# Last routing of a two-layer cross-attention and mixture-of-experts kernel: masks by overwriting chosen logits, expert codes on ScalarE, the inverse sum stored with each row, 44 gathered and 20 dense experts

## The chip, the cores and the metric

The kernel runs on one core of a Trainium2 chip. The metric is the device time of one execution in microseconds (us); the time before is 667.13 us, the median of 3 runs (667.10 to 667.65).

## What is computed

`x` and a context `ctx` are 16 tiles of 128 rows of 256 numbers. Four stages each add to the residual `x`, always from a layer-normed copy of it: (1) a decay-masked attention against the context, (2) a layer of 8 large experts of which each row takes 2, (3) a softmax attention over features, (4) a layer of 64 small experts of which each row takes 6, beside one shared expert. The change touches stage 4 alone. Its reference, with N = 2048 rows, C = 256, E = 64, 32 hidden numbers per expert, and a capacity of 128 rows per expert:

```python
shared = silu(g_s) * y_s @ w_shared_down            # y_s, g_s = split(x @ w_shared_up)
scores = sigmoid(x @ w_gate)                        # N x 64
_, topk_idx = top_k(scores, 6)
w = take_along_axis(scores, topk_idx); w = w / w.sum(-1)
pos = (running count of the rows that chose this expert) - 1
valid = pos < 128                                   # later rows of a full expert are dropped
out_r = (silu(g_r) * v_r) @ w_down[e]               # g_r, v_r = split(x_disp[e] @ w_up[e])
x = x + shared + sum over the 6 experts of w * out_r, where valid
```

## The kernel before

The engines are programmed one by one and meet by counted semaphores (`Steps`); nothing is scheduled by a compiler. For stage 4 one Python generator, `plan()` (line 554), fixes one order of named steps. Every engine walks through the same list and emits its own part of each step, so the list is the order of work on every engine's queue. What is not in the list is a pipeline over the 16 tiles ahead of it (`unrolled`), which norms a tile (`p_norm`), turns it on TensorE, splits it into a high and a low part (`p_high`, `p_low`), multiplies it with the gate and the shared weights into 192 columns (`p_gates`), copies those to `lgs` on ScalarE (`p_gate`), and finds the eight largest of the 64 logits and their places on VectorE (`p_max`, `p_find`).

Experts 0 to ND-1 are dense: all 2048 rows go through them, four experts and four tiles at a time. One such dense step is `up` (12 matmuls of 512 columns into two banks, `g` and `v`, `d_up`), a Silu on ScalarE (`d_gate`), `vmul` (Silu times value, `d_inner`), `wmul` (times the row's weight, `d_weigh`, from a tile `wrep` that SP's DMAs spread over the partitions) and `down` (8 matmuls of 256 columns, `d_down`; the first step of each block of four tiles adds 8 for the shared expert). With ND = 24 there are 4 blocks of 6 steps, 24 in all. A block ends with two additions into `x_res` (`d_result`).

The other NS = 40 experts are gathered. POOL fetches the up to 128 chosen rows of expert i by an indirect DMA (`gather1`), TensorE turns them (`sturn`), multiplies them (`sup`), and after a Silu and a product for four experts together (`sinner`, `sspread`) comes the last matmul (`sdown`), whose result VectorE multiplies with the row's weight (`s_weigh`, into a ring `ys1` of four). POOL then adds the rows to one of two accumulators in HBM by an indirect DMA that adds (`scatter1`). The accumulators alternate; each addition waits until the one before it on the same accumulator has landed, and `s_weigh` of expert i waits until scatter i-4 has landed. On POOL's queue the list puts gather i+11 before scatter i, and the gathered tiles have 12 buffers (`NX`), so POOL first issues 12 gathers and from then on alternates scatter and gather. The dense steps are dealt out between the gathered experts in proportion: three are done before (`FIRST`), four are left for the end (`LAST`), 17 lie between.

What decides whom an expert gets is the routing, between the two. `q_mask` makes the 0/1 mask of the six chosen logits of eight tiles by six VectorE instructions (greater or equal to the sixth, less those equal to it but later in the row). `q_place` counts the rows per expert on TensorE (`pos`). `q_weights` forms the sum of the six sigmoids, its inverse, and the shared expert's product; ScalarE then scales all weights of a row by the inverse (`q_scale`), and SP stores them behind the row in HBM (`store_weights`). `q_keys` finds each row's six experts and its place in each; its last instruction writes a one-hot `code` of 48 x NS. `q_codes` turns it into two codes per chosen pair, the tile (8 multiplications) and the partition (one). `q_places` (`hotp`) writes a one-hot of the place, two halves for each half h of the tiles; `q_tables` (`table`) multiplies both on TensorE into the list of rows per expert, and `q_index` (`index`) makes the DMA's indices `idx1`. `q_valid` masks the dense experts' weights by the capacity, `q_turns` (`turn`) turns them on TensorE, ScalarE copies them (`q_keep`), SP stores and spreads them.

At the end SP loads the two accumulators (`fin`), first the odd one (a1), then the even one (a0), which takes also the last expert; VectorE adds them to `x_res` (`z_sum`), and SP stores `out`.

## Time and profile before

| | us |
|---|---|
| median of 3 runs | 667.13 |
| the profiled execution's own time | 668.08 |
| its span, from the first to the last instruction | 666.3 |
| busy PE / DVE / ACT / POOL | 553.8 / 418.8 / 276.9 / 224.4 |
| stage 4 by the trace: tiles' pipeline and routing, first gather, first scatter, last scatter | from 437, 491.3, 512.4, 644.0 |

How to read it: the engines are PE (TensorE's matmuls), PEld (its weight loads), DVE (VectorE), ACT (ScalarE), POOL (GpSimd) and SP with the DMA queues. A busy PE is not PE at its peak, because matmuls overlap: the time that one takes in a row is its latency, and the distance between the starts of two is what it costs. PEclk is the granted TensorE clock as a share of full speed.

### The profile page before, as it was taken

What the parts mean: (1) busy time and instruction counts of PE and PEld (TensorE: products, weight loads), DVE (VectorE), ACT (ScalarE), POOL (GpSimd) and SP (SyncE); (2) the same over time, 40 slices, a digit from 0 to 9 for tenths busy, and PEclk for the clock granted to TensorE, in tenths of its full rate; (3) what the DMA queues carried; (4) which work ended last, traced back from release to release, by engine and by line L of the source; (5) the groups of instructions that cost most, each with busy time, mean ns of one, the idle gap of its engine ahead of it and who ended that gap; (6) DMA issues with size and microseconds to landing.
All of it is one profiled execution on the core that took longest, in us unless ns stands there. A gap on an engine that the chain in (4) does not pass through costs nothing.

```text
span 666.3 us, 10968 instructions
## 1 busy us (share of the span) xinstructions
PE 553.8 (83%) x2894; PEld 452.7 (68%) x2896; DVE 418.8 (63%) x986; ACT 276.9 (42%) x605; POOL 224.4 (34%) x211
## 2 busy tenths in 40 slices
PE   4898677457999999999996068878699999999884
PEld 3787366345888888888884046666587788788663
DVE  2455688675777777777774688769941434443446
ACT  3344345416666566665663047645312122122110
POOL 1114000111444444444432600000034777787530
PEclk9899999656999999999999569979799999999998
DMA  9200399553111111111120990021153565666577
GB/s 273 59 0 0 106 373 355 175 168 112 40 51 52 47 45 55 51 48 47 46 48 1 356 306 1 1 79 49 57 157 96 107 117 116 121 112 122 85 173 254
DMA packets 57169, 74.32 MB, mean 112 GB/s; under 512 B 8622, under 2 KB 42224, under 8 KB 57137
## 3 DMA queue, kind: packets, MB, share of 16 engines
q1 hardware_dynamic: 45168, 52.42, 24.7%
q0 software_dynamic: 11424, 21.12, 14.7%
q10 hardware_dynamic: 544, 0.39, 0.2%
q8 instruction: 16, 0.26, 0.2%
q14 instruction: 17, 0.13, 0.1%
HBM read 52.83 MB, written 21.99 MB: 112 GB/s over the span
## 4 chain that ended last, share of the span: by engine, by line
PE 67%; DVE 16%; issue 5%; DMA 5%; ACT 4%; DVEq 1%; SPq 1%; POOL 0%; ACTq 0%; POOLq 0%
PE bank L1936 10%; PE bank L155 9%; PE bank L157 9%; PE bank L156 9%; PE bank L2049 5%; PE bank L2084 3%; PE bank L1958 2%; PE bank L1927 2%; DMA rows<-in_ctx 2%; PE bank L1793 2%; PE bank L2067 2%; PE bank L1788 2%; PE bank L1900 1%; PE bank L2045 1%; DVE smx L1523 1%
## 5 line engine op out<-in xcount | busy, mean ns | idle before, releaser
L1465 DVE TENSOR_TENSOR wsp_w_lo<-W,wsp_w_hi 128x1024 fp32r<-128x1024 f32 x78 | 95.5, 1225 | 47.5 <-ACT wsp_w_hi L1031 38.9
L852 POOL DMA_INDIRECT xg<-xn_rows,stage_g x39 | 41.0, 1051 | 127.9 <-issue 81.2
L884 POOL DMA_INDIRECT xg<-x_rows,idx x40 | 39.9, 997 | 121.2 <-DVE idx L1675 109.3
L1031 ACT ACTIVATE wsp_w_hi<-W 128x1024 fp32r x78 | 78.7, 1068 | 4.2 <-DVE rt_left L1379 4.2
L894 POOL DMA_INDIRECT acc_rows<-ys,idx x40 | 64.4, 1610 | 38.0 <-DVE ys L1715 21.9
L1936 PE MATMUL bank<-W,hTc 128*128 x312 | 73.8, 379 | 1.3 <-DVE ys L1446 1.3
L155 PE MATMUL bank<-wsp_w_hi,xTc_hi 128*128 128x512 f32 x156 | 72.7, 466 | 2.7 <-DVE xTc_lo L1453 2.7
L1936 PEld LDWEIGHTS bank<-W,hTc 128*128 128x128 f32 x312 | 58.9, 189 | 11.0 <-issue 1.9
L157 PE MATMUL bank<-wsp_w_hi,xTc_lo 128*128 128x512 f32 x156 | 62.1, 398 | 0.0
L156 PE MATMUL bank<-wsp_w_lo,xTc_hi 128*128 128x512 f32 x156 | 61.5, 394 | 0.0
L857 POOL DMA_INDIRECT y_rows<-ys,stage_s x39 | 50.6, 1296 | 25.5 <-DVE ys L1446 15.1
L1013 ACT ACTIVATE sa<-bank 128x512 f32<-128x512 f32 x39 | 23.3, 598 | 73.0 <-PE bank L157 73.0
L1118 ACT ACTIVATE gated<-bank 128x512 f32<-128x512 f32 x24 | 14.3, 597 | 78.0 <-PE bank L157 78.0
L1958 PE MATMUL bank<-xn,ctx 128*128 128x256 f32 x64 | 21.2, 461 | 30.3 <-DVE xn L1516 28.6
L155 PE MATMUL bank<-x,wup_d_hi 128*128 128x512 f32 x96 | 44.1, 460 | 2.0 <-DVE gated L1680 1.6
L2049 PE MATMUL bank<-wdn,hTd 128*128 128x256 f32 x192 | 45.5, 381 | 0.0
L1715 DVE TENSOR_SCALAR ys<-bank,xg 128x256 f32<-128x256 f32 x40 | 19.2, 481 | 40.6 <-PE bank L2084 35.7
L1124 ACT ACTIVATE xgT<-bank 128x256 f32<-128x256 f32 x40 | 15.3, 383 | 65.0 <-PE bank L2058 65.0
L2049 PEld LDWEIGHTS bank<-wdn,hTd 128*128 128x128 f32 x192 | 35.9, 189 | 6.9 <-issue 1.0
L157 PE MATMUL bank<-x,wup_d_lo 128*128 128x512 f32 x96 | 38.5, 401 | 0.0
L1958 PEld LDWEIGHTS bank<-xn,ctx 128*128 128x128 f32 x64 | 12.7, 220 | 38.0 <-issue 24.4
L156 PE MATMUL bank<-x,wup_d_hi 128*128 128x512 f32 x96 | 38.5, 401 | 0.0
(275 smaller groups left out, 1232.2 us busy)
## 6 DMA issues: line engine op xcount, KB each, us to landing
W<-in_L_ffn_w SPq DMA_DIRECT2D x24, 512.0 KB, 9.8
wrep<-wt_rows SPq DMA_DIRECT2D x96, 64.0 KB, 2.6
acc_rows<-zeros SPq DMA_DIRECT2D x2, 2176.0 KB, 11.7
yin<-y_rows SPq DMA_DIRECT2D x4, 1024.0 KB, 9.1
fin<-acc_rows SPq DMA_DIRECT2D x8, 512.0 KB, 6.5
xn_rows<-rows SPq DMA_DIRECT2D x16, 128.0 KB, 4.3
wdn<-in_L_ffn_w_down SPq DMA_DIRECT2D x1, 2048.0 KB, 17.0
x_rows<-xn SPq DMA_DIRECT2D x16, 128.0 KB, 1.7
```

The lines of the kernel that those rows point to most:

```text
L155: pe.matmul(out, lh, rh, start=first, stop=False, **kw)
L156: pe.matmul(out, lh, rl, start=False, stop=False, **kw)
L157: return pe.matmul(out, ll, rh, start=False, stop=last, **kw)
L852: pool.indirect_dma_start(xg[:, u, :], None, xn_rows, bass.IndirectOffsetOnAxis(stage_g[:, u, :].bitcast(U32), 0)).then_inc(e_xg[u], 16)
L857: pool.indirect_dma_start(y_rows, bass.IndirectOffsetOnAxis(stage_s[:, u, :].bitcast(U32), 0), ys[:, u, :], None, bounds_check=B * P * TOP ...
L884: pool.indirect_dma_start(xg1[:, i % NX, :], None, x3_rows, bass.IndirectOffsetOnAxis(idx1[:, i:i + 1].bitcast(U32), 0)).then_inc(s_got[i ...
L894: pool.indirect_dma_start(acc_rows[a], bass.IndirectOffsetOnAxis(idx1[:, i:i + 1].bitcast(U32), 0), ys1[:, i % 4, :], None, compute_op=ALU ...
L1031: act.activation(wsp[n][0][:, u, :], part, ACT.Copy).then_inc(e_whi[n].step("hi"), 1)
L1465: dve.tensor_tensor(wsp[n][1][:, u, :], part, wsp[n][0][:, u, :].bitcast(F32), ALU.subtract).then_inc(e_wlo[n].step("lo"), 1)
L1936: mm = pe.matmul(y_c, hTc[:, u, k, :], w2_part[:, k * D:(k + 1) * D], start=k == 0, stop=k == KI - 1)
L1958: mm = pe.matmul(sc_d[t % 2][:, k, :], ctx2[:, t, k * P:(k + 1) * P], xn2[:, t % 2, :], start=True, stop=True)
L2049: mm = pe.matmul(y_d[j // 2][:, j % 2, :], hTd[:, s % 3, j * P:(j + 1) * P], wdn[:, g, :], start=False, stop=g == GD - 1 and j % 2 == 1, s ...
```

## The change

- `p_find` (the search for the eight places) gives way to `p_gone`: `lgs` has two guard columns with the value 2^127 ahead of the 64 logits, so that the eight largest are the guards and the six chosen; `match_replace` writes the row with these eight overwritten by -2^127 to `mask1`, and `p_mask`, once per eight tiles inside the tiles' pipeline, compares with that mark. `q_mask` is gone.
- ScalarE's copy of the gate's 192 columns becomes two, `lgs` (64) and `shared` (128).
- The weights are no longer scaled on ScalarE. The inverse sum is written as column 65 of `wt1` and stored with columns 1 to 64 behind each row; `s_weigh` multiplies by both scalars in one instruction, and `q_valid` has a second multiplication for the dense weights, and takes over the shared product.
- `q_codes` runs on ScalarE; `q_tables` waits for it there.
- ND = 20: 4 blocks of 5 dense steps, 20 in all, 13 of them between the gathered experts; NS = 44.
- The first part of `plan()` has a new order; SP stores the weights at `sums`.

```diff
+GUARD = 8 - TOP1
+TOP = 2.0 ** 127
+GONE = -2.0 ** 127
-ND = 24
+ND = 20
...
+        yield "sums", 0
+        yield "sums", 1
+        yield "pos", 0
         yield "up", 0
-        yield "mask", 0
-        yield "pos", 0
-        yield "mask", 1
         yield "pos", 1
+        yield "keys", 0
+        yield "codes", 0
         yield "vmul", 0
         yield "up", 1
-        yield "sums", 0
-        yield "sums", 1
-        yield "keys", 0
-        yield "codes", 0
+        yield "keys", 1
+        yield "codes", 1
         yield "hotp", 0
+        yield "hotp", 1
+        yield "vmul", 1
+        yield "up", 2
+        yield "table", 0
         yield "valid", 0
         yield "turn", 0
         yield "turn", 1
         for i in range(NR):
             yield "spread", i
-        yield "vmul", 1
-        yield "up", 2
-        yield "hotp", 1
-        yield "keys", 1
-        yield "table", 0
-        yield "codes", 1
+        yield "hotp", 2
+        yield "vmul", 2
+        yield "hotp", 3
+        yield "up", 3
+        yield "table", 1
+        yield "index", 0
         yield "valid", 1
         yield "turn", 2
         yield "turn", 3
         yield "wmul", 0
-        yield "hotp", 2
-        yield "vmul", 2
-        yield "hotp", 3
-        yield "table", 1
+        yield "down", 0
         yield "wmul", 1
-        yield "index", 0
-        yield "down", 0
-        yield "up", 3
         yield "down", 1
         yield "wmul", 2
         yield "down", 2
...
         def store_weights(h):
-            sp.wait_ge(q_wt.sem, q_wt.at(h, f"w{HB - 1}"))
+            sp.wait_ge(q_act.sem, q_act.at(0, f"sig{h}"))
+            sp.wait_ge(q_w.sem, q_w.at(h, "rsum"))
             sp.dma_start(x3_rows[h * HB * P:(h + 1) * HB * P, D:RW].rearrange("(a p) e -> p a e", p=P),
-                         octet(wt1, h)).then_inc(q_wst[h], 16)
+                         octet(wt1, h)[:, :, 1:E1 + 1]).then_inc(q_wst[h], 16)
...
         def p_gate(t):
             act.wait_ge(p_gs.sem, p_gs.at(t, "gs"))
-            act.activation(lgs[:, t, :], gs_p[t % 2], ACT.Copy).then_inc(p_act.step("copy"), 1)
+            act.activation(lgs[:, t, GUARD:GUARD + E1], gs_p[t % 2][:, 0:E1], ACT.Copy).then_inc(p_act.step("logits"), 1)
+            act.activation(shared[:, t, :], gs_p[t % 2][:, E1:GS], ACT.Copy).then_inc(p_act.step("shared"), 1)
...
+        def q_codes(h):
+            gate = octet(shared, h)[:, :, HS:2 * HS]
+            act.activation(gate, gate, ACT.Silu).then_inc(q_code.step("silu"), 1)
+            act.wait_ge(q_key.sem, q_key.at(h, "hot"))
             for j in range(HB):
-                t = h * HB + j
-                act.activation(wt1[:, t, :], wt1[:, t, :], ACT.Copy, scale=sums[:, 1, t:t + 1]
-                               ).then_inc(q_wt.step(f"w{j}"), 1)
+                n = slice(j * TOP1, (j + 1) * TOP1)
+                act.activation(code[:, h, 0, n, :], code[:, h, 1, n, :], ACT.Copy, scale=float(h * HB + j + 1)
+                               ).then_inc(q_code.step(f"n{j}"), 1)
+            act.wait_ge(q_code.sem, q_code.at(h, f"n{HB - 1}"))
+            act.activation(code[:, h, 1, :, :], code[:, h, 1, :, :], ACT.Copy, scale=spare[:, 1:2]
+                           ).then_inc(q_code.step("t"), 1)
...
+        def p_gone(t):
+
             dve.wait_ge(q_max.sem, q_max.at(t, "top"))
-            dve.max_index(idx8[:, t, :], top8[:, t, :], lgs[:, t, 0:E1]).then_inc(q_find.step("index"), 1)
+            dve.match_replace(mask1[:, t, :], top8[:, t, :], lgs[:, t, :], GONE).then_inc(q_find.step("gone"), 1)
+
+        def p_mask(t):
+            if t % HB == HB - 1:
+                h = t // HB
+                dve.wait_ge(q_find.sem, q_find.at(t, "gone"))
+                dve.tensor_scalar(octet(mask1, h), octet(mask1, h), GONE, None, ALU.is_equal
+                                  ).then_inc(q_top.step("mask"), 1)
...
         def q_valid(h):
             dve.wait_ge(q_pos.sem, q_pos.at(h, "pos"))
-            dve.wait_ge(q_wt.sem, q_wt.at(h, f"w{HB - 1}"))
-            dve.scalar_tensor_tensor(out=octet(hw, h)[:, :, HS:HS + ND], in0=pos_p[h][:, :, 0:ND], scalar=float(CAP1 - CHOSEN),
+            mine(q_w, h, "rsum")
+            part = octet(hw, h)[:, :, HS:HS + ND]
+            dve.scalar_tensor_tensor(out=part, in0=pos_p[h][:, :, 0:ND], scalar=float(CAP1 - CHOSEN),
                                      in1=octet(wt1, h)[:, :, 0:ND], op0=ALU.is_lt, op1=ALU.mult
                                      ).then_inc(q_val.step("valid"), 1)
+            mine(q_val, h, "valid")
+            dve.tensor_tensor(part, part, spread_to(octet(wt1, h)[:, :, E1:E1 + 1], HB, ND), ALU.mult
+                              ).then_inc(q_val.step("scaled"), 1)
+            dve.wait_ge(q_code.sem, q_code.at(h, "silu"))
+            both = octet(shared, h)
+            dve.tensor_tensor(octet(hw, h)[:, :, 0:HS], both[:, :, HS:2 * HS], both[:, :, 0:HS], ALU.mult
+                              ).then_inc(q_hs.step("hs"), 1)
...
-            dve.tensor_scalar(ys1[:, i % 4, :], y_s, xg1[:, i % NX, D + ND + i:D + ND + i + 1], None, ALU.mult
-                              ).then_inc(s_ys.step("y"), 1)
+            row_w, row_sum = D + ND + i - 1, D + E1 - 1
+            dve.tensor_scalar(ys1[:, i % 4, :], y_s, xg1[:, i % NX, row_w:row_w + 1], xg1[:, i % NX, row_sum:row_sum + 1],
+                              ALU.mult, ALU.mult).then_inc(s_ys.step("y"), 1)
...
+        dve.memset(lgs[:, :, 0:GUARD], TOP).then_inc(p_top.step("guard"), 1)
-        unrolled(B, (0, p_norm), (1, p_low), (4, p_max), (5, p_find))
+        unrolled(B, (0, p_norm), (1, p_low), (4, p_max), (5, p_gone), (6, p_mask))
```

## Rows read from the trace of the kernel before

**Rows 1.** A stretch: its us, busy of PE, PEld, DVE, ACT, POOL; PEclk; DMA share; GB/s.

```profile
543.49:612.05 68.56, 67.90 (x355) 55.49 (x354) 26.74 (x50) 14.43 (x34) 52.76 (x40) 1.00 0.62 120
```

**Rows 2.** Timeline of POOL: start, length, line, what, [idle before <-releaser].

```profile
512.36 1.59 POOL L894 DMA_INDIRECT acc_rows<-ys,idx  x1 [6.29 <-DVE ys L1715]
...
560.71 1.87 POOL L894 DMA_INDIRECT acc_rows<-ys,idx  x1 [0.30 <-issue]
...
566.07 0.99 POOL L884 DMA_INDIRECT xg<-x_rows,idx  x1 [0.30 <-issue]
...
576.92 1.59 POOL L894 DMA_INDIRECT acc_rows<-ys,idx  x1 [0.31 <-issue]
...
625.25 1.55 POOL L894 DMA_INDIRECT acc_rows<-ys,idx  x1 [1.06 <-DMA acc_rows<-ys,idx]
...
629.92 1.55 POOL L894 DMA_INDIRECT acc_rows<-ys,idx  x1 [1.12 <-DMA acc_rows<-ys,idx]
...
637.59 1.74 POOL L894 DMA_INDIRECT acc_rows<-ys,idx  x1 [1.15 <-DMA acc_rows<-ys,idx]
```

**Rows 3.** Timeline of PE: the last matmuls of three dense steps in that loop.

```profile
546.44 1.89 PE L2049 MATMUL bank<-wdn,hTd 128*128 128x256 f32 x8
...
553.73 1.89 PE L2049 MATMUL bank<-wdn,hTd 128*128 128x256 f32 x8
...
561.93 1.89 PE L2049 MATMUL bank<-wdn,hTd 128*128 128x256 f32 x8
```

**Rows 4.** Timeline of DVE: the `wmul` of one dense step.

```profile
560.42 0.69 DVE L1687 TENSOR_TENSOR hTd<-gated,wrep 128x512 f32<-128x512 f32 x1
```

**Rows 5.** The chain that ended last, through the routing: start, length, engine, what.

```profile
457.80 0.59 DVE least L1585
...
463.43 0.68 DVE gated L1680
...
465.92 0.41 DVE key L1617
...
467.96 2.08 DVE code L1636
470.06 1.15 DVE code L1644 x8
...
484.61 0.46 PE bank L2013 x4
...
486.44 3.08 PE bank L2021 x48
489.52 1.92 PE bank L2045 x8
491.44 1.92 PE bank L2049 x8
496.12 3.45 PE bank L2049 x16
502.31 1.73 PE bank L2049 x8
```

**Rows 6.** Groups by line in stage 4: shapes, count, busy us, mean ns.

```profile
L1661 DVE TENSOR_TENSOR hotp<-place,rt_b_irep 128x3072 bf16<-128x3072 bf16 x4 | 7.0, 1753 | 0.1
L1576 DVE FIND_INDEX8 idx<-top,lgs 128x8 uint32<-128x64 f32 x16 | 3.5, 219 | 0.0
```

**Rows 7.** Timeline of ACT and DVE: sigmoids, scaled copies, the indices' last instruction.

```profile
457.12 1.15 ACT L1094 ACTIVATE wt<-lgs 128x512 f32<-128x512 f32 x2
...
469.87 2.49 ACT L1106 ACTIVATE wt<-wt,sums 128x64 f32<-128x64 f32 x10
...
490.31 0.18 DVE L1675 TENSOR_SCALAR idx<-found 128x40 int32<-128x40 f32 x1
```

**Rows 8.** Busy time by stretch, columns as in rows 1: the granted clock in the routing.

```profile
470.00:472.00 2.00, 0.00 (x0) 0.00 (x0) 1.93 (x11) 2.00 (x9) 0.00 (x0) 1.00 0.24 65
...
480.00:481.00 1.00, 1.00 (x4) 0.66 (x3) 0.97 (x7) 0.00 (x0) 0.00 (x0) 0.50 0.43 143
```

More of the change, by code:

```diff
@@ L495, in build @@
     p_gs = Steps(a_proj, "gs", B)
-    p_act = Steps(a_kept, "copy", B)
-    q_act = Steps(a_q, "sig0 sig1 eight0 eight1 silu0 silu1")
+    p_act = Steps(a_kept, "logits shared", B)
+    p_top = Steps(mo_rs[2], "guard")
+    q_act = Steps(a_q, "sig0 sig1 six0 six1")
     tiles8 = [str(j) for j in range(HB)]
     q_max = Steps(g_mx, "top", B)
-    q_find = Steps(g_rs, "index", B)
-    q_top = Steps(a_ln, "sixth least same later drop mask", 2)
-    q_w = Steps(a_gate, "sum rsum hs", 2)
-    q_wt = Steps(q_act, " ".join("w" + j for j in tiles8), 2)
+    q_find = Steps(g_rs, "gone", B)
+    q_top = Steps(a_ln, "mask", 2)
+    q_w = Steps(a_gate, "sum rsum", 2)
+    q_hs = Steps(q_w, "hs", 2)
+    q_code = Steps(q_act, "silu " + " ".join("n" + j for j in tiles8) + " t", 2)
     q_pos = Steps(a_sc, "pos", 2)
-    q_key = Steps(b_mask, " ".join(["key", *("k" + j for j in tiles8), "part whole place hot", *("n" + j for j in tiles8), "t"]), 2)
-    q_val = Steps(f_stat, "valid", 2)
+    q_key = Steps(b_mask, " ".join(["key", *("k" + j for j in tiles8), "part whole place hot"]), 2)
+    q_val = Steps(f_stat, "valid scaled", 2)
     q_hotp = Steps(w1_lo, " ".join(f"hotp{j}" for j in range(HOTS)), 2)
@@ L750, in _ @@
         for what, i in plan():
-            if what == "keys":
+            if what == "sums":
                 store_weights(i)
@@ L1137, in _ @@
                 q_keep(i)
-            elif what == "sums":
-                q_scale(i)
+            elif what == "codes":
+                q_codes(i)
             elif what == "sturn":
@@ new lines, in p_max @@
+            if t == 0:
+                mine(p_top, 0, "guard")
+            dve.wait_ge(p_act.sem, p_act.at(t, "logits"))
+            dve.max(top8[:, t, :], lgs[:, t, :]).then_inc(q_max.step("top"), 1)
+        def p_gone(t):
+            dve.wait_ge(q_max.sem, q_max.at(t, "top"))
+            dve.match_replace(mask1[:, t, :], top8[:, t, :], lgs[:, t, :], GONE).then_inc(q_find.step("gone"), 1)
[5 more added lines that the diff above has]
+                                  ).then_inc(q_top.step("mask"), 1)
@@ L1595, in q_weights @@
         def q_weights(h):
-            dve.wait_ge(q_act.sem, q_act.at(0, f"eight{h}"))
-            dve.tensor_reduce(octet(sums[:, 0], h), octet(sig8, h)[:, :, 0:TOP1], X, ALU.add).then_inc(q_w.step("sum"), 1)
+            dve.wait_ge(q_act.sem, q_act.at(0, f"six{h}"))
+            dve.tensor_reduce(octet(sums, h), octet(sig6, h), X, ALU.add).then_inc(q_w.step("sum"), 1)
             mine(q_w, h, "sum")
-            dve.reciprocal(octet(sums[:, 1], h), octet(sums[:, 0], h)).then_inc(q_w.step("rsum"), 1)
@@ L1600, in q_weights @@
-            dve.wait_ge(q_act.sem, q_act.at(0, f"silu{h}"))
-            shared = octet(lgs, h)[:, :, E1:GS]
-            dve.tensor_tensor(octet(hw, h)[:, :, 0:HS], shared[:, :, HS:2 * HS], shared[:, :, 0:HS], ALU.mult
-                              ).then_inc(q_w.step("hs"), 1)
+            dve.reciprocal(octet(wt1, h)[:, :, E1], octet(sums, h)).then_inc(q_w.step("rsum"), 1)
         def q_valid(h):
             dve.wait_ge(q_pos.sem, q_pos.at(h, "pos"))
-            dve.wait_ge(q_wt.sem, q_wt.at(h, f"w{HB - 1}"))
@@ L1638, in q_keys @@
                               ).then_inc(q_key.step("hot"), 1)
-        def q_codes(h):
-            mine(q_key, h, "hot")
-            for j in range(HB):
-                n = slice(j * TOP1, (j + 1) * TOP1)
-                dve.tensor_scalar(code[:, h, 0, n, :], code[:, h, 1, n, :], float(h * HB + j + 1), None, ALU.mult
-                                  ).then_inc(q_key.step(f"n{j}"), 1)
-            mine(q_key, h, f"n{HB - 1}")
-            dve.tensor_scalar(code[:, h, 1, :, :], code[:, h, 1, :, :], spare[:, 1:2], None, ALU.mult
-                              ).then_inc(q_key.step("t"), 1)
         def q_places(hj):
@@ L1726, in _ @@
         after(dve, g_o, w1_lo)
-        unrolled(B, (0, p_norm), (1, p_low), (4, p_max), (5, p_find))
+        dve.memset(lgs[:, :, 0:GUARD], TOP).then_inc(p_top.step("guard"), 1)
+        unrolled(B, (0, p_norm), (1, p_low), (4, p_max), (5, p_gone), (6, p_mask))
         after(dve, p_const)
         for what, i in plan():
-            if what == "mask":
-                q_mask(i)
-            elif what == "sums":
+            if what == "sums":
                 q_weights(i)
@@ L1737, in _ @@
                 q_keys(i)
-            elif what == "codes":
-                q_codes(i)
             elif what == "hotp":
@@ L1988, in p_gates @@
             if t >= 2:
-                pe.wait_ge(p_act.sem, p_act.at(t - 2, "copy"))
+                pe.wait_ge(p_act.sem, p_act.at(t - 2, "shared"))
             for k in range(KD):
@@ L2016, in q_tables @@
         def q_tables(h):
[L2017 removed]
+            pe.wait_ge(q_code.sem, q_code.at(h, "t"))
             for j in range(HOTS):
```

65 lines of the change are left out of this document (19 added, 46 removed).

## The prediction

> **What bounds the kernel now.** I read the page first (PE is busiest), then the chain of waits, then busy time by stretch, then POOL's timeline, because only stage 4 changes and it has three parts with different limits.
>
> In the tiles' pipeline and the routing, until the first gathered tile is turned at 504.0 (the end of the last row of [rows 5]), VectorE is never idle for long: the chain goes through its masks (457.80 to 463.4), its keys and its codes, and TensorE waits; from 470 to 472 it does nothing [rows 8]. Then come the gathered experts. There PE looks like the bound: 67.90 us busy of 68.56 [rows 1]. But POOL's timeline shows a second limit as near. A scatter takes 1.59, a gather 0.99, and 0.30 lies ahead of each [rows 2]: 3.18 per expert, and the five from 560.71 to 576.92 took 16.21, 3.24 each, POOL waiting for nothing. TensorE's side: from the end of one dense step to the next is 7.29 with two experts (546.44 to 553.73) and 8.20 with three (553.73 to 561.93) [rows 3]. Two and a half experts thus cost PE 7.75, 3.10 each, and the blocks' ends come on top. The two limits lie within a few per cent; together they made 68.56 for 20 experts, 3.43 each [rows 1]. Behind the last gather the limit changes: a scatter waits for the landing of the one before it on its accumulator, 4.67 for two (625.25 to 629.92, released by the DMA) [rows 2]. From the last but one scatter (637.59) to the end of the span, 666.3, there are 28.7 us of loads, additions and stores.
>
> **The change, part by part: the routing.** I follow the new order and compare the time at which the first gathered tile can be turned.
>
> Match and marks: the 16 searches of 0.219 each [rows 6] become 16 overwritings, which the trace does not show; the guard columns and the first half's comparison come on top, the last tile's logits are copied a little earlier. Lower bound -0.3 (the smaller copy); upper +2.2 (each overwriting half as long again, 1.8, and 0.4 for the rest). The nearest row is the search itself, the same pass over the same columns: I take +0.5. ScalarE's split copy adds about 0.25 per tile (a 64-wide copy's distance is 2.49 / 10 [rows 7]) and hides in its wait for the turned tile. What goes is the mask chain, 5.6 us.
>
> The sigmoids began at 457.12 and take 1.15 [rows 7]; with 0.5 of delay, 0.25 for the first short sigmoid and 0.7 for two sums with inverse (four operations like the 0.18 in [rows 7]) `keys 0` starts at 459.7. From there, in order of the list:
> - `keys 0`: 465.92 to 470.06 was 4.14 [rows 5]; `code` and `key` grow by 44/40: 4.4, to 464.1. `vmul 0` 0.68, to 464.8. `keys 1` 4.4, to 469.2. `hotp 0`, `hotp 1` 1.75 each [rows 6], to 472.7. `vmul 1`, to 473.4.
> - On PE the value half of `up 2` (an `up` is 2.74, from 499.57 to 502.31 [rows 5]) 1.37, to 474.8; `table 0` 3.08, to 477.9; two turns 1.83 (484.61 to 486.44), to 479.7; `up 3` 2.74, to 482.4, while VectorE does `hotp 2`, `vmul 2`, `hotp 3`; `table 1` 3.08, to 485.5.
> - `index` 0.97 (489.52 to 490.49 [rows 5, 7]), to 486.5; `valid 1`, three instructions of at most 0.68, 1.4, to 487.9; two turns 1.83, to 489.7; `down 0` with the shared expert 3.84, `down 1` and `down 2` 3.45, `up 4` 2.74, `down 3` 1.73: 501.5.
>
> Before, the same point was 504.0: **2.5 us earlier**. The whole gain is `up 3`, now ahead of the tables; the 5.6 us of masks are eaten because both keys now precede the first table.
>
> Codes on ScalarE: two 512-wide sigmoids take 1.15 and a 64-wide scaled copy 0.249 [rows 7], so a copy costs 0.249 and 0.73 us per further thousand columns. Eight of 264 columns are 3.2, the last of 2112 is 1.7: 4.9 us per half, against VectorE's 1.15 and 0.7 [rows 5]. Codes 0 run from 464.1 to 469.0 and `table 0` starts at 474.8: cover 5.8. Behind them on ScalarE queue the Silus of `up 1` (done by 470, `vmul 1` at 472.7) and of `up 2` (behind codes 1, done by 476, `vmul 2` at 478: cover 2). I cost the move at nothing. The ScalarE page of the Trainium skill ("ScalarE: Activation LUTs", section "Rules for kernel authors") speaks against it: multiplications belong on VectorE, up to about three times faster in bf16. The rows agree in kind; by that rule, were the codes on the path, the sum would be 3.0 us longer per late half, and this is a rival below.
>
> Weights: 16 scaled copies leave ScalarE (0.249 each), one broadcast multiplication per half joins VectorE (inside the 1.4). The store of the weights moves ahead of everything on SP's queue, waits for the second sum only, and leaves before the turned weights need SP. `s_weigh`'s second scalar reads the same row: 0, at most 0.05 per expert in POOL's cover.
>
> **The experts.** Four dense steps go, four gathered experts come. A third expert cost PE 0.91 (8.20 less 7.29), by other neighbours up to 1.3; take 1.2, so a dense step is about 4.8. PE loses 4 x 4.8 less 4 x 1.2, 14.4 us. A dense step now stands behind every three experts: 8.3 on PE against 9.6 on POOL. So POOL limits the loop, and its part grows: 32 scatters that alternate with gathers instead of 28, and 10 more up to the last but one. The first lies at 512.36 - 2.5 = 509.9 (its distance from the first turn is the same work). Then 32 x 3.23 = 103.4, to 613.3: 3.23 is the floor of 3.18 and a share of the stretched ones (1.87 at 560.71, beside a `wmul` at 560.42 [rows 2, 4]). Then 10 x 2.335 = 23.3, to 636.6. Before it was 637.59: **1.0 us earlier**. The rest follows as before: the last scatter waits for that one's landing, the loads of `fin` for both, and PE, with as many dense steps left as before, can start them 2 us earlier (expert 43's weighing needs scatter 39's landing, 629.6 and 4).
>
> Upstream, loads and splits of 20 instead of 24 dense experts get shorter beside the loads of stage 2's result: 0.
>
> **Sum.** The profiled execution's own time is 668.08, 0.95 above the median. 668.08 - 1.0 = 667.1; against the median **666.1**. Within 0.2% (1.33 us) this kernel's measurement can't tell a change from none.
>
> **Rivals.**
> 1. The scatters' tail gets quicker: with a POOL that is behind, a scatter may find its predecessor landed. At POOL's own 1.55 + 0.30 the ten take 18.5 instead of 23.3: 661.3. For: in [rows 2] the wait is only 1.1 of each second. Against: the landing has no reason to change.
> 2. PE is the only bound and POOL follows: 14.4 and 2.5 less, 650.2. For it speaks the busy share in [rows 1], PE 99% against POOL 77%. The Trainium skill ("Perfetto Trace Analysis", section "Identifying the Most-Contended Engine") says to optimize the engine of highest occupancy first; it names weight loads as TensorE's measure, 81% here, still above POOL. Against: 3.24 per expert with POOL waiting for nothing [rows 2].
> 3. Slower: TensorE's clock falls in the routing. Before, PE stood still from 470 to 472 and then ran at 1.2 GHz, 0.50 of the clock, still so at 480 to 481 [rows 8], but `table 0` came after that. Now PE waits in two pieces (about 467 to 469 and 471 to 473) just before the value half of `up 2`, `table 0`, the turns and `up 3`, all on the path. If the clock falls before 475, some 7 us of path work (an estimate from the time between these two rows) run at half speed, 3.5 us more: 669.6. Against: the pauses are shorter, with half an `up` between.
> 4. Slower: POOL starves as before. At the 3.43 of [rows 1] instead of 3.23 the 32 take 6.4 more, 672.5; half of it is likelier, 669.3. It decides where a block's end (3 us more on PE) falls on a PE with no lead. Against: PE gains 1.3 us on POOL in each round.
> 5. The codes come late in one half, 3.0 more: 669.1. Against: the covers.
>
> **How the numbers follow.** Forecast 0.52, with its own range 664.0 to 668.3 (the floor 3.18 gives -1.6; the match bounds -0.8 and +1.7). Rival 1 0.14, rival 2 0.04, rival 3 0.17, rival 4 0.10, rival 5 0.03. The range reaches to rival 1 and past 3 and 5: 661.0 to 670.5. Faster by over 0.2%: 0.21 of the forecast's 0.52, rivals 1 and 2: 0.39. Same: 0.24 of the forecast, 0.05 of weak forms of 3 and 4: 0.29. Slower: 0.07, and what is left of 3, 4 and 5: 0.32.
>
> **What would show it.** First turn near 501.5 and first scatter near 509.9; POOL's scatters 3.2 apart with 0.30 ahead of each from the first on; PE with gaps of about 1.3 us a round, its busy share in the loop below 90%; last but one scatter near 636.6; clock 1.00 between 470 and 490; codes on ScalarE ended 5 us before `table 0`. The forecast is wrong if POOL has idle time in the loop, if the tables are reached after 476, or if the tail is not 2.3 a scatter.

## The result and the profile after

The changed kernel is slower: 674.85 us, median of 4 runs (673.31 to 677.7), against 667.12 before, a ratio of 1.0123 with an interval of 1.0088 to 1.0157. The forecast was 666.1, in a range up to 670.5. The profiled execution took 673.31, its span 671.4 (before 668.08 and 666.3).

The routing first. TensorE's timeline of the changed kernel: start, duration, engine, line, operation, tiles, shape and count, and in brackets how long it stood idle before and what released it. L158 is a matmul of `up`, L2011 the tables, L2003 the turned weights, L2035 and L2039 the downs, L2048 the first turned tile of a gathered expert.

```profile
468.09 0.50 PE L158 MATMUL bank<-x,wup_d_hi 128*128 128x512 f32 x1 [2.06 <-ACT gated L1122]
...
471.77 0.79 PE L158 MATMUL bank<-x,wup_d_hi 128*128 128x512 f32 x1 [1.96 <-DVE gated L1671]
472.37 0.63 PE L159 MATMUL bank<-x,wup_d_hi 128*128 128x512 f32 x1
...
474.50 3.50 PE L2011 MATMUL bank<-code,hotp 128*128 128x88 bf16 x48
...
482.40 3.30 PE L2011 MATMUL bank<-code,hotp 128*128 128x88 bf16 x48
487.99 0.61 PE L2003 MATMUL bank<-ident,hw 128*84 128x128 f32 x4 [2.29 <-DVE hw L1606]
489.37 0.61 PE L2003 MATMUL bank<-ident,hw 128*84 128x128 f32 x4 [0.78 <-ACT hwT L1115]
489.91 3.71 PE L2035 MATMUL bank<-wsd_raw,hwT 64*128 64x256 f32 x8
493.55 7.05 PE L2039 MATMUL bank<-wdn,hTd 128*128 128x256 f32 x24
500.25 0.58 PE L158 MATMUL bank<-x,wup_d_hi 128*128 128x512 f32 x1
...
504.90 0.38 PE L2048 MATMUL bank<-ident,xg 128*128 128x128 f32 x2
```

TensorE stands still three times for about 2 us, 2.06, 1.96 and 2.29. Behind the second pause the matmuls of `up 2` start 0.43 apart and last 0.63; elsewhere they start 0.23 apart and last 0.39. Behind the third, downs 0 to 2 take from 489.91 to 500.25, 10.3 us. The view by stretches shows why: its columns are the stretch and its length, then the busy time and count of TensorE, its weight loads, VectorE, ScalarE and POOL, then the granted clock, the DMA share and GB/s.

```profile
465.00:470.00 5.00, 2.75 (x11) 1.56 (x9) 4.93 (x6) 4.97 (x10) 0.00 (x0) 0.95 0.00 0
470.00:475.00 5.00, 3.23 (x13) 2.32 (x14) 2.89 (x5) 3.60 (x6) 0.00 (x0) 0.50 0.01 3
...
480.00:485.00 5.00, 5.00 (x52) 4.38 (x51) 0.56 (x1) 1.06 (x2) 0.00 (x0) 1.00 0.41 102
485.00:490.00 5.00, 1.94 (x20) 1.43 (x19) 4.12 (x11) 0.59 (x1) 2.17 (x2) 1.00 0.65 144
490.00:495.00 5.00, 5.00 (x12) 3.50 (x13) 0.29 (x1) 0.59 (x1) 3.78 (x5) 0.50 0.64 180
495.00:500.00 5.00, 5.00 (x20) 4.26 (x19) 0.69 (x1) 0.00 (x0) 3.78 (x5) 0.82 0.82 251
```

Twice the clock is 0.50, 1.2 GHz instead of 2.4: behind the first two pauses and behind the third. The same happened once in the kernel before [rows 8]: all twelve matmuls of `up 2` ran 0.43 apart there, on the path, ahead of `table 0`. Its rows of TensorE (`up 2`, `table 0`, `table 1`, the first down) and, last, of VectorE (a one-hot):

```profile
476.11 0.78 PE L155 MATMUL bank<-x,wup_d_hi 128*128 128x512 f32 x1
...
481.32 3.29 PE L2021 MATMUL bank<-code,hotp 128*128 128x80 bf16 x48
...
486.27 3.24 PE L2021 MATMUL bank<-code,hotp 128*128 128x80 bf16 x48
489.45 1.99 PE L2045 MATMUL bank<-wsd_raw,hwT 64*128 64x256 f32 x8
...
485.37 1.75 DVE L1661 TENSOR_TENSOR hotp<-place,rt_b_irep 128x3072 bf16<-128x3072 bf16 x1
```

But little of it showed: VectorE, hardly idle until then, ended the last one-hot at 487.12, and the second half of `table 1` needs that. By an estimate from these rows a faster `up 2` would have brought the end of `table 1` forward by at most some 0.7 us (487.12 and half of the table's 3.2, instead of 489.45).

Next POOL's timeline, which answers to [rows 2]: L893 is a scatter, L883 a gather.

```profile
513.44 1.59 POOL L893 DMA_INDIRECT acc_rows<-ys,idx  x1 [10.43 <-DVE ys L1707]
...
615.52 0.98 POOL L883 DMA_INDIRECT xg<-x_rows,idx  x1 [0.30 <-issue]
616.81 1.59 POOL L893 DMA_INDIRECT acc_rows<-ys,idx  x1 [0.30 <-issue]
...
640.33 1.65 POOL L893 DMA_INDIRECT acc_rows<-ys,idx  x1 [1.04 <-DMA acc_rows<-ys,idx]
```

From the first scatter, 513.44, to the one 32 later, 616.81, are 103.37 us, 3.23 each, with 0.30 ahead of each but one (0.70); ten more take 23.5. This is the forecast's loop, only 3.5 us late. From the last but one scatter to the end of the span are 31.1 us (before 28.7). TensorE's timeline of that end (L2074 is a gathered expert's down):

```profile
618.23 0.67 PE L2074 MATMUL bank<-wdn,hTz 128*128 128x256 f32 x2 [2.00 <-DVE ys L1707]
621.32 1.22 PE L2074 MATMUL bank<-wdn,hTz 128*128 128x256 f32 x2 [1.81 <-DVE ys L1707]
...
624.04 0.63 PE L159 MATMUL bank<-x,wup_d_hi 128*128 128x512 f32 x1
...
637.42 1.22 PE L2074 MATMUL bank<-wdn,hTz 128*128 128x256 f32 x2 [0.64 <-DVE ys L1707]
...
659.10 3.73 PE L2039 MATMUL bank<-wdn,hTd 128*128 128x256 f32 x16
```

Here TensorE waits for `ys`, the weighing of the expert before. At 618 and 621 the weighing itself waits for a scatter's landing, as the chain of waits has it (start, duration, what):

```profile
616.81 3.81 DMA acc_rows<-ys,idx
620.72 0.56 DVE ys L1707
```

From 632 on it is only the weighing, 0.64 to 0.73 us each time. Behind the waits a gathered down takes 1.22 instead of 0.70, and the dense steps at 622 and 638 run at half speed. The last down starts at 659.10 (before 654.00), and by the chain that ended last the rest follows it.

### The profile page after: what moved, and what is told of

It is laid out like the page before. It is cut to its first block, busy times and chain, and to the rows that moved or that the text cites. A ratio compares the mean times of both kernels' runs of the same rounds, so it can differ in the third digit from the quotient of the medians.

```text
span 671.4 us, 10872 instructions
## 1 busy us (share of the span) xinstructions
PE 551.5 (82%) x2848; PEld 447.6 (67%) x2849; DVE 411.3 (61%) x959; ACT 282.1 (42%) x625; POOL 234.3 (35%) x219
## 4 chain that ended last, share of the span: by engine, by line
PE 61%; DVE 14%; issue 9%; DMA 5%; POOL 5%; ACT 4%; DVEq 1%; SPq 0%; ACTq 0%; POOLq 0%
PE bank L1925 10%; PE bank L158 8%; PE bank L160 8%; PE bank L159 8%; PE bank L2039 3%; PE bank L1947 2%; PE bank L1916 2%; POOL xg L883 2%; PE bank L2074 2%; DMA rows<-in_ctx 2%; POOL acc_rows L893 2%; PE bank L1782 2%; PE bank L1777 2%; PE bank L2035 1%; DMA acc_rows<-ys,idx 1%
## 5 line engine op out<-in xcount | busy, mean ns | idle before, releaser
L883 POOL DMA_INDIRECT xg<-x_rows,idx x44 | 44.3, 1007 | 119.5 <-DVE idx L1666 106.4
L893 POOL DMA_INDIRECT acc_rows<-ys,idx x44 | 70.2, 1595 | 31.6 <-DVE ys L1707 16.0
L158 PE MATMUL bank<-wsp_w_hi,xTc_hi 128*128 128x512 f32 x156 | 72.5, 465 | 2.7 <-DVE xTc_lo L1457 2.7
L1707 DVE TENSOR_SCALAR ys<-bank,xg 128x256 f32<-128x256 f32 x44 | 23.8, 542 | 43.5 <-PE bank L2074 30.9
L1128 ACT ACTIVATE xgT<-bank 128x256 f32<-128x256 f32 x44 | 16.9, 383 | 68.1 <-PE bank L2048 68.1
L158 PE MATMUL bank<-x,wup_d_hi 128*128 128x512 f32 x80 | 39.4, 492 | 4.8 <-DVE gated L1671 2.7
L2074 PE MATMUL bank<-wdn,hTz 128*128 128x256 f32 x88 | 31.7, 444 | 12.1 <-DVE ys L1707 11.5
L1122 ACT ACTIVATE gated<-bank 128x512 f32<-128x512 f32 x20 | 11.9, 595 | 67.4 <-PE bank L160 67.4
L2039 PE MATMUL bank<-wdn,hTd 128*128 128x256 f32 x160 | 39.4, 394 | 0.0
L2039 PEld LDWEIGHTS bank<-wdn,hTd 128*128 128x128 f32 x160 | 31.0, 197 | 6.7 <-issue 1.3
L158 PEld LDWEIGHTS bank<-wsp_w_hi,xTc_hi 128*128 128x128 f32 x156 | 29.9, 192 | 7.5 <-DVE xTc_lo L1457 3.1
```

Of the source, the lines that this page charges most:

```text
L158: pe.matmul(out, lh, rh, start=first, stop=False, **kw)
L883: pool.indirect_dma_start(xg1[:, i % NX, :], None, x3_rows, bass.IndirectOffsetOnAxis(idx1[:, i:i + 1].bitcast(U32), 0)).then_inc(s_got[i ...
L893: pool.indirect_dma_start(acc_rows[a], bass.IndirectOffsetOnAxis(idx1[:, i:i + 1].bitcast(U32), 0), ys1[:, i % 4, :], None, compute_op=ALU ...
L2039: mm = pe.matmul(y_d[j // 2][:, j % 2, :], hTd[:, s % 3, j * P:(j + 1) * P], wdn[:, g, :], start=False, stop=g == GD - 1 and j % 2 == 1, s ...
L2074: pe.matmul(y_s, hTz[:, q % 2, i % Q, :], wdn[:, GD + q, :], start=True, stop=True).then_inc(s_dn.step("y"), 1)
```

## The experiments

Each was timed in five rounds beside the kernel before, whose median there was 666.81 us for runs 1 to 4, 666.99 for 5 to 8, 666.82 for 9 to 12 and 666.30 for 13 and 14. The changed kernel itself was timed apart from them, in 4 runs, and its profiled execution, 673.31, was the fastest of these; so gains over it by the medians and by the profiles differ by up to 1.5 us (run 3: 7.2 and 5.7). As the stages before the routing move by up to 3 us from profile to profile, the first turn is given as its distance from the last copy of logits: 47.1 before, 49.0 after (504.90 less 455.94).

**1 and 2: each half of the change alone.**

```
 1, the kernel after:          2, the kernel before:
-ND = 20                      -ND = 24
+ND = 24                      +ND = 20
```

> The changed kernel with 24 dense and 40 gathered experts again, so the routing's edits alone. Theory A (the loss has two places: in the routing TensorE's clock falls to 1.2 GHz before table 0 and before the first down, which brings the first turned tile 1.0 us later than before; behind that, the move of four experts makes POOL set the loop, and TensorE, kept waiting by it, runs its last dense steps at half clock): here the loop is TensorE's as before, the first turn near 504.5 and the time 667.7, between 667 and 669. Rival B (the routing's delay is the whole loss, the move of the experts costs nothing): near 674. Rival C (the routing's edits gain their 2.5 us once the codes are small again): below 666.

> The kernel before with 20 dense and 44 gathered experts, so the move of the experts alone. Theory A: first turn near 504.5 (two wider codes and keys, 0.3 us each), first scatter near 513.0, scatters 3.23 apart, the last but one near 640, the clock at 0.5 in parts of the last 50 us: 673 to 675. Rival B (the move costs nothing, the routing is the loss): 667 to 668. Rival D (the move gains what it was costed at, 3.4 us, and the routing spoils it): near 664.

Measured: the routing alone 670.37 us, ratio 1.0051 (1.0034 to 1.0067); the experts alone 670.27, ratio 1.0063 (1.004 to 1.0085). Neither half pays for the other: both lose, and the losses add up to about that of the whole, 1.1% against 1.2%. Rivals B, C and D fall with that; theory A's numbers missed both, 2.7 us too low and 2.7 to 4.7 too high. In the first, the turn came at 48.4, 1.3 later than before, as expected, but only one of the two falls of the clock came with it: it stayed 1.00 from 455 to 485, behind pauses of 1.53 and 2.21 us, and was 0.50 from 490 to 495. In its profile the last logits came 1.5 later and the loop took 1.9 more (first scatter to last but one, 127.13 against 125.23), at a clock of 1.00; runs 13 and 14 look for its cause. In the second the turn is as before (47.4); its loop took 1.95 more, of which the forecast's own sum has 1.5 (126.7 against 125.2), and its end 1.2 more, with a mean clock of 0.81 between 600 and 645.

**3: the wait ahead of turn 2 taken away.**

```
         yield "hotp", 3
+        yield "valid", 1
         yield "up", 3
         yield "table", 1
         yield "index", 0
-        yield "valid", 1
         yield "turn", 2
```

> The changed kernel with the second half's valid weights made on VectorE before table 1 instead of behind the index, so that TensorE goes from table 1 straight into the second half's turns. The wait of 2.29 us ahead of turn 2 goes in every theory. Theory A (the clock fell because of that wait): downs 0 to 2 run at 2.4 GHz, 7.3 instead of 10.3 us, the first turn is 5.3 us earlier, near 499.6, and as POOL's loop follows rigidly the time is near 669.5. Rival (the clock fell for another reason, only the wait goes): first turn near 502.6, time near 672.5. Rival (the gathers' landing sets the first turn): no earlier than 504, time unchanged at 674.9.

Measured: 667.63 us, ratio 1.0005 (0.9988 to 1.0022). The first turn is at 43.2, 5.8 earlier than in the changed kernel, of which the wait explains 2.3; the granted clock from 480 to 500 is 1.00 instead of 0.83. The turn is theory A's (499.53); its time, 669.5, was 1.9 too high. The two rivals, of 2.3 us and of none, fall.

**4: nothing moved, TensorE kept at work in its three pauses.**

```
+        def warm(n):
+            w = wup_d[0][:, 0, 0, 0, :, :].rearrange("p e h -> p (e h)")
+            for _ in range(n):
+                pe.matmul(y_d[0].rearrange("p a d -> p (a d)"), w, x3[:, 0, 0, 0:BT], ...)
         def q_turns(b):
+            if b == HB // TB:
+                warm(9)
 ...
         def d_up(s):
 ...
+                if s == 2:
+                    warm(9 - v)
```

> The changed kernel with useless matmuls of 512 columns in TensorE's queue where it stood still: nine ahead of up 2's gate half, eight ahead of its value half, nine ahead of turn 2, 0.22 us each, their output overwritten later. No wait and no order is changed. Theory A (the clock alone is at fault in the routing): up 2's value half takes 1.4 instead of 2.7 us, table 0 3.1 instead of 3.5, downs 0 to 2 7.3 instead of 10.3; the first turn is 4.8 us earlier, near 500.1, and the time near 670. Rival (the slow matmuls wait for weights or PSUM, not the clock): 674.9 or up to 1 us more, as the useless ones push the others back.

Measured: 667.51 us, ratio 1.0017 (1.0003 to 1.0031), some 2.5 below theory A's time; first turn at 44.3, 4.7 earlier (4.8 expected). By stretches, to be laid beside those of the changed kernel:

```profile
465.00:470.00 5.00, 4.98 (x22) 3.83 (x21) 5.00 (x4) 4.97 (x11) 0.00 (x0) 1.00 0.00 0
470.00:475.00 5.00, 4.79 (x44) 3.79 (x44) 2.81 (x6) 3.17 (x5) 0.00 (x0) 1.00 0.00 0
...
485.00:490.00 5.00, 4.06 (x22) 2.67 (x20) 3.42 (x7) 1.18 (x2) 3.65 (x3) 1.00 0.44 132
490.00:495.00 5.00, 5.00 (x24) 4.43 (x24) 0.69 (x1) 0.00 (x0) 3.77 (x4) 1.00 0.79 232
495.00:500.00 5.00, 5.00 (x25) 4.10 (x23) 0.00 (x0) 0.60 (x1) 3.78 (x4) 1.00 0.86 254
```

No useful work is moved here, and 26 useless matmuls are added; the clock alone gives the 4.7 us back. That settles the cause in the routing. The section "HAM oscillation — how this bites in real kernels" of the Trainium skill's page "TensorE: Matmul & The Clock Gate" describes this: waits between bursts of matmuls let the clock fall, and the next burst starts slow. The trace agrees: 0.50 behind the pauses, 1.00 once they are filled.

**5: the same in the tail; 6: one dense step moved from behind the loop into it.**

```
 5:      def s_down(i):
 ...
+            if i >= 35:
+                pe.wait_ge(s_kept.sem, s_kept.at(min(i + 6, NS - 1), "copy"))
+                warm({35: 2, 36: 7, 37: 6}.get(i, 2))      # into bank 6
 6:
-LAST = 4
+LAST = 3
 ...
+        for g in range(NB - LAST):
+            yield "sum", (1, g)
         while done < NB * GD:
```

> The changed kernel, routing untouched, with useless matmuls of 512 columns (0.22 us each) ahead of the last nine gathered experts' downs, where TensorE waited for ys: two, seven, six, then two each, into a bank that is free there. Theory A (in the tail the price is TensorE's clock): the dense step at 622 and the one at 638 run at 2.4 GHz, 2.1 and 2.5 us shorter, the downs of the gathered experts 0.71 instead of 1.23; TensorE's last down ends 3 to 4 us earlier and the time is near 671, against 675 for the changed kernel. Rival E (the end is set by the scatters' landings and the loads behind them): no change, 675. The first turn stays near 505 either way.

> The changed kernel with three dense steps kept for behind the loop instead of four, so 14 of 20 run between the gathered experts. Theory A (POOL sets the loop, TensorE has room in it, and the end is TensorE's): scatters stay 3.23 apart, the last gathered down stays near 637, TensorE's last down ends one step, 4.46 us, earlier, near 656.5, and the time is 670.5 to 671.5. Rival E (the end is the scatters'): 675. Rival F (TensorE sets the loop after all): the scatters' distance grows by 0.1 to 0.2, the time stays 675.

Measured: 672.52 us, ratio 1.0086 (1.0061 to 1.011), and 673.13, ratio 1.0088 (1.0067 to 1.011). Both lie below the changed kernel by 0.4%, but their intervals overlap with its own, and both lie between theory A's times and the 675 of rivals E and F. By time alone this is open; the profiles say more. With useless matmuls the end lies 27.3 us behind the last but one scatter (640.49 of 667.8) instead of 31.1. Its stretches of the tail, and below them those of the changed kernel:

```profile
620.00:625.00 5.00, 4.56 (x22) 3.62 (x23) 2.11 (x4) 0.60 (x2) 3.54 (x3) 1.00 0.55 65
...
635.00:640.00 5.00, 3.97 (x17) 2.54 (x15) 2.38 (x4) 0.60 (x1) 3.10 (x2) 1.00 0.45 54
640.00:645.00 5.00, 5.00 (x23) 4.07 (x23) 1.38 (x2) 0.00 (x0) 1.55 (x1) 1.00 0.92 194
```

```profile
620.00:625.00 5.00, 3.68 (x9) 2.91 (x10) 2.38 (x4) 0.00 (x0) 3.37 (x3) 0.50 0.51 59
...
635.00:640.00 5.00, 3.80 (x8) 2.61 (x9) 2.33 (x5) 0.00 (x0) 3.10 (x2) 0.50 0.55 55
640.00:645.00 5.00, 5.00 (x15) 3.54 (x15) 1.66 (x3) 0.60 (x1) 1.65 (x1) 0.64 0.77 125
```

So the clock costs 3.8 us in the changed kernel's tail by the profile, 2.5 by the time (0.37% of 667); by the profile rival E falls. The moved step gave 2.3 in the profile (28.8 us behind the last but one scatter), not 4.5: the scatters stayed 3.24 apart, so the loop had room and rival F falls, but the first sum, which the edit put ahead of the next step, made VectorE wait for its load, and the step's product behind it, and TensorE behind that.

**7 and 8: the path shortened by order.** The product of `up 1` goes ahead of the one-hots, with the edit of run 3; in 8 also that of run 6.

```
+        yield "vmul", 1
         yield "hotp", 0
         yield "hotp", 1
-        yield "vmul", 1
```

> The changed kernel with the valid weights early (as in the run before that did this alone) and with VectorE's product of up 1 ahead of the two one-hots of the first half instead of behind them, so that up 2's value half follows its gate half without a wait. Theory A: no wait of 1.96 us in up 2, it runs at 2.4 GHz, table 0 can start near 471 and ends with the second one-hot near 474, the whole chain moves 3.5 to 4 us: first turn near 495.7 in a run whose last logits are copied at 456; time 663.5 to 664.5 (667.6 less 3.5). Rival G (table 0 or 1 waits for the codes on ScalarE): table 1 not before 480, first turn as with the valid weights alone, near 499.5, time 667.5.

> The three moves together: valid weights early, product of up 1 first, three dense steps behind the loop. Theory A: the routing's and the tail's gains add, first turn near 495.7 and TensorE's last down 4.5 us earlier than in the run without the third: 659.5 to 660.5, 1.0% below the kernel before. Rival E (with the routing mended the scatters' landings and the loads of the sums set the end): 663.5 to 664.5, the third move gives nothing.

Measured: 663.53 us, ratio 0.9938 (0.9915 to 0.9961), first turn at 41.1; and 663.89, ratio 0.9947 (0.993 to 0.9964), first turn at 39.4. The seventh is faster than the kernel before, by theory A's number; rival G falls. One sign of theory A failed in it, that `up 2` runs at 2.4 GHz. The routing of 7 and 8 is the same and leaves one pause ahead of `up 2`; TensorE's rows of `up 2`'s first matmul and of the table behind it, in 7 and then in 8:

```profile
468.17 0.50 PE L158 MATMUL bank<-x,wup_d_hi 128*128 128x512 f32 x1 [2.05 <-ACT gated L1122]
...
472.62 3.30 PE L2011 MATMUL bank<-code,hotp 128*128 128x88 bf16 x48
```

```profile
467.94 0.50 PE L158 MATMUL bank<-x,wup_d_hi 128*128 128x512 f32 x1 [2.06 <-ACT gated L1124]
...
470.79 3.30 PE L2013 MATMUL bank<-code,hotp 128*128 128x88 bf16 x48
```

In 7 `up 2` took 4.45 us, most of it at half clock; in 8, behind the same pause, 2.85. These 1.6 us are the difference of the two first turns. Runs 10 and 11 have this routing too, and there the clock fell as in 7.

In the eighth the third move gave nothing, as rival E has it, but not for E's reason. Its chain of waits (start, duration, what):

```profile
629.90 3.85 DMA acc_rows<-ys,idx
633.77 4.78 DMA fin<-acc_rows
638.74 0.97 issue
639.71 0.69 DVE gated L1673
640.45 0.80 PE bank L158
641.25 0.43 PE bank L159
```

A scatter lands, the load of the sums follows, VectorE adds it (1.22 us, of which the chain shows 0.97 as "issue"), then makes the step's product, and the matmul behind it finds the clock fallen once more: 0.43 a matmul. The loop, too, was longer than in the seventh, 128.75 us against 127.29; run 11, without the move, has 128.04, so at most half of that is clear of the spread between profiles.

**9: the routing with both orders, but 24 dense experts** (`ND = 24` and the edits of run 7).

> The routing's edits with both orders mended (valid weights early, product of up 1 first), but 24 dense and 40 gathered experts, so that TensorE sets the loop and is not kept waiting in it. Theory A: first turn near 40.6 us behind the last logits' copy as in the run with both orders (48.4 in the run of the routing alone), and the whole of it reaches the end, 670.4 less 7.8: 661.5 to 663.5; clock 1.00 from 500 to 650. Rival H (the move of the experts was right and only the clock spoiled it): slower than with 20 dense experts, 665 or more.

Measured: 660.53 us, ratio 0.9900 (0.9882 to 0.9919), the fastest up to here and 1.0 below theory A's range; first turn at 38.9. Rival H falls: with the routing mended, 24 dense experts are not slower than 20 (660.53 against 663.53). That they are faster is not shown, as the intervals just overlap. TensorE in the loop and in its last part:

```profile
500.00:600.00 100.00, 97.59 (x505) 78.62 (x505) 40.73 (x74) 21.02 (x51) 70.53 (x53) 1.00 0.57 111
620.00:640.00 20.00, 18.09 (x76) 13.73 (x76) 6.39 (x11) 1.80 (x3) 10.04 (x7) 1.00 0.61 123
```

It is busy 98% of the loop and at full clock to its end, where the changed kernel had 0.67 from 620 to 640.

**10 and 11: the tail mended on run 7.** In 10, three steps behind the loop with the first sum behind the first of them; in 11, run 5's useless matmuls.

```
-LAST = 4
+LAST = 3
 ...
-            if NB * GD - done < NB:
-                yield "sum", (1, NB - 1 - NB * GD + done)
+            for g in {2: (0,), 1: (1, 2), 0: (3,)}[NB * GD - done]:
+                yield "sum", (1, g)
```

> Both orders mended and three dense steps behind the loop, as in the run of both orders, but the first sum stands behind the first of these steps instead of ahead of it, so that VectorE does not wait for the load of the sums before the step's product. Theory A (that wait ate the gain): TensorE's last down ends 4 to 6 us earlier, the end then hangs on the last scatter's landing and its loads: 661.5 to 662.5. Rival E (the last scatter's landing was the bound already): 663.5 to 664.

> Both orders mended, 20 dense experts, and the useless matmuls in the tail. Theory A: the tail's clock is worth what it was worth on the changed kernel, 2.4 us: 661.0, between 660.5 and 661.5, clock 1.00 from 600 to 650. Rival E: 663.5.

Measured: 662.14 us, ratio 0.9918 (0.9896 to 0.9941), and 661.68, ratio 0.9927 (0.9908 to 0.9947). Both are below run 7 and near theory A's numbers, but their intervals overlap with run 7's, so by time alone this stays unclear. By the profile, the end of the tenth lies 25.6 us behind the last but one scatter, against 29.4 in the seventh and 27.8 in the eighth, with a loop as long as the eighth's: the place of the sum had cost 2.2 us. In the eleventh it is 28.2, and the clock from 600 to 645 is 0.96, not the expected 1.00: from 625 to 635 TensorE still had slow stretches (0.85 and 0.81).

**12: nothing moved, useless matmuls in the routing and in the tail** (the edits of runs 4 and 5).

> The changed kernel with no work moved, but useless matmuls at all the places where TensorE stood still, in the routing and in the tail. Theory A (both losses are the clock's, and they add): 667.5 less 2.4, 665 to 665.5, which is where the change was forecast (666.1), with first turn near 500 and clock 1.00 in the routing and from 600 to 650. Rival I (the two overlap: the earlier loop had already taken the tail's loss back): 667.5.

Measured: 666.28 us, ratio 0.9990 (0.9976 to 1.0004), first turn at 44.3, clock 1.00 from 455 to 500 and from 600 to 645. With TensorE's clock kept up the change takes about the 666.1 us that were forecast, no measurable difference from before; in the profile that is in part chance, as the loop took 0.6 more than forecast (127.3) and the end 1.3 less. The time lies between theory A's 665 to 665.5 and rival I's 667.5, and settles nothing between them. The gains of runs 4 and 5 over the changed kernel, 1.06% and 0.37%, nearly add (1.33%); but the profiles speak in part for rival I. Run 4, at the changed kernel's clock of 0.81 from 600 to 645, already ends 29.5 us behind its last but one scatter instead of 31.1, so that useless matmuls in the tail bring 2.1 more there and not 3.8. By the profiles run 4 gained 6.1 us of span: 4.7 in the routing, 1.6 at this end and 0.4 ahead of the routing, less 0.6 in the loop.

**13 and 14: the second scalar of the weighing.** Run 1 had lost 1.9 us in a loop at full clock. In 13, run 1 without the second factor, so that this kernel leaves out the division by the sum; in 14, run 9 with the weights multiplied by the inverse sum once for a half.

```
 13 and 14:
-            dve.tensor_scalar(ys1[:, i % 4, :], y_s, xg1[:, i % NX, row_w:row_w + 1], xg1[:, i % NX, row_sum:row_sum + 1],
-                              ALU.mult, ALU.mult).then_inc(s_ys.step("y"), 1)
+            dve.tensor_scalar(ys1[:, i % 4, :], y_s, xg1[:, i % NX, row_w:row_w + 1], None, ALU.mult
+                              ).then_inc(s_ys.step("y"), 1)
 14, in q_valid:
+            every = octet(wt1, h)[:, :, 0:E1]
+            dve.tensor_tensor(every, every, spread_to(octet(wt1, h)[:, :, E1:E1 + 1], HB, E1), ALU.mult
+                              ).then_inc(q_val.step("scaled"), 1)
 ...
-            dve.tensor_tensor(part, part, spread_to(octet(wt1, h)[:, :, E1:E1 + 1], HB, ND), ALU.mult
-                              ).then_inc(q_val.step("scaled"), 1)
 14, in store_weights, now called at "valid":
-            sp.wait_ge(q_act.sem, q_act.at(0, f"sig{h}"))
-            sp.wait_ge(q_w.sem, q_w.at(h, "rsum"))
+            sp.wait_ge(q_val.sem, q_val.at(h, "scaled"))
```

> The routing alone (24 dense experts, as in run 1), but each gathered expert's result is multiplied by its weight only; the multiplication by the inverse sum is left out, so this kernel leaves out part of the computation. Theory Y (the second scalar makes each of these operations on VectorE 0.06 us longer, 0.54 instead of 0.48, and where TensorE sets the loop that lies on the path): the stretch from the first scatter to the last but one is 125 to 125.5 us instead of 127.1, and the time 668.5 to 669 instead of 670.4. Rival J (the loop got longer for another reason, the scalar is hidden): 127 and 670.4.

> 24 dense experts with both orders mended, as in run 9, and the weights multiplied by the inverse sum once for a half on VectorE (512 columns, about 0.7 us, where it has idle time ahead of the turns), stored then, so that a gathered expert's result again takes one scalar; the whole computation is done. Theory Y: the loop 125.3 instead of 127.25 us, the time 658.5 to 659.2. Rival J: the loop stays, 660.5 to 661. Rival K (the later store of the second half holds up the first gather): first turn later than 40 us behind the last logits' copy, 661 or more.

Measured: 668.57 us, ratio 1.0026 (1.0009 to 1.0043), the loop 125.3 us (640.12 less 514.80) instead of 127.1; and 660.00, ratio 0.9891 (0.9862 to 0.992), the loop 125.1 (630.22 less 505.12) instead of 127.25, first turn at 38.9. The weighing in the loop, of run 9 and of run 14 (VectorE, durations in ns, least, median and most; first and last start):

```profile
L1707 DVE TENSOR_SCALAR ys<-bank,xg x25: 534/543/545, 516.9 to 598.7; 128x256 f32<-128x256 f32 x25
```

```profile
L1707 DVE TENSOR_SCALAR ys<-bank,xg x25: 472/483/485, 517.4 to 598.0; 128x256 f32<-128x256 f32 x25
```

Theory Y holds for the loop: 0.06 us on each of 40 small operations is 2.4 us, and where TensorE sets the loop, 1.8 to 2.2 of them show. Rival J falls. What rival K feared came about, but hidden: the first gather started 32.5 us behind the last logits instead of 27.3, and the first turn came no later. By time alone run 13 can't be told from run 1 nor 14 from 9, as their intervals overlap, and 14 stayed 0.8 above theory Y's range; against the kernel before, it is 1.1% faster.

## Why the prediction was wrong, by its steps

- **What bounds the loop**: right. POOL, 3.23 per expert from the first scatter on, and 126.9 us from the first to the last but one (forecast 126.7). The dense steps' saving on TensorE was worth nothing there; rivals 1, 2 and 4 did not come. One sign failed: PE was busy for 93% of this loop (96.46 of 103.37 us), not below 90%, so it had less slack than the sum gave it.
- **Match and marks**: too dear. Overwriting takes what the search took [rows 6], 0.21, and the first keys started at 458.41, not 459.7. Of these 1.3 us 0.8 are not the change's: in this profile stage 4 began that much earlier (last copy of logits at 455.94, before 456.75).

```profile
456.60 0.21 DVE L1583 MATCH_REPLACE8 mask<-top,lgs 128x66 bf16<-128x66 f32 x1
458.41 0.47 DVE L1618 TENSOR_TENSOR key<-ebase,bank 128x352 f32<-128x352 f32 x1
```

- **Keys to table 1**: table 0 at 474.8, table 1's end at 485.5, down 0 at 489.7 were forecast; 474.5, 485.7 and 489.9 came. This is luck, two errors that cancel: the 1.3 us of the earlier keys were lost again to `up 2`'s value half and `table 0` at 1.2 GHz (2.73 and 3.33 us from start to start instead of 1.37 and 3.08). The forecast had kept this as rival 3, at 3.5 us and 0.17.
- **Down 0 to the first turn**: here the sum failed. It has "`down 0` with the shared expert 3.84, `down 1` and `down 2` 3.45", 7.3 us at full clock; they took 10.3. The forecast itself puts `index` and `valid 1`, 2.4 us, ahead of the turns on the path, and rival 3 asked what such a pause does to the clock only at `up 2`. So the step that failed is the price of a matmul behind a wait: it was taken at full clock. First turn 504.9 instead of 501.5; measured from the last logits it is 49.0 instead of 44.6 (47.1 less 2.5), 4.4 late, close to the 4.7 that run 4 gave back by the clock alone.
- **Codes on ScalarE**: right, hidden. A half takes 2.62 and 2.06 (forecast 3.2 and 1.7); codes 0 ended at 467.6, 6.9 ahead of `table 0`. Yet they had an effect that the price of nothing left out and only rival 3 held: the Silu of `up 1` stood behind them until 467.46, and that was the first of TensorE's pauses.
- **Weighing by two scalars**: "0, at most 0.05 per expert in POOL's cover" held, since POOL sets this loop; the price is 0.06, just above that bound, and without the cover (run 1) it was 1.8 us in the loop.
- **The end**: "The rest follows as before" is the second step that failed, and with it that PE "can start them 2 us earlier". A TensorE that is kept waiting by POOL gets no lead from its slack: it waits for landings and weighings, its clock falls, and the last dense steps cost more. 31.1 us instead of 28.7 behind the last but one scatter; runs 5 and 12 bring it to 27.3 and 27.4.

Of the profiled execution, forecast 667.1 and measured 673.3, the late first scatter is 3.5 and the end 2.4. The "wrong if" of the forecast named POOL, tables and tail, which all held; its sign of a clock at 1.00 between 470 and 490 failed (0.50 from 470 to 475), and for the downs behind 490 and for the tail it asked for none.

## What to carry to other kernels

Price a matmul by the clock that it will find, which hangs on what TensorE did just before: ask of every new pause, on the path or not, which matmuls stand behind it. Work taken from TensorE in a stretch that another engine limits may not only bring nothing, it can make pauses whose price is paid by the matmuls of the next stretch; here 24 dense experts with a full TensorE were no slower than 20 with an idle one (660.5 us against 663.5, and 661.7 with useless matmuls in the tail). Work that needs only old results (here the second half's valid weights) belongs in an engine's idle time before the wait, not behind it.

## What was not expected of the hardware

Pauses of about 2 us can be enough: behind 2.06 and 1.96 us, with half an `up` of 1.7 us between, the clock was 0.50, and behind 2.29 us followed by eight turns with another 0.78 of pause it was again. But the length of a pause does not settle it: behind one of 2.05 the clock fell in run 7 and behind one of 2.06 in run 8 it did not, nor behind 1.53 and 2.21 in run 1. And 26 useless matmuls made the kernel 6 to 7 us faster. Overwriting eight chosen values per row costs the same 0.21 us as finding their places. A second factor read from a row costs 0.06 us on a 128x256 operation (0.543 against 0.483).
